# A three-part decoder on eight cores: the inputs' remainders on POOL, feed-forward normalisation in PSUM, one rotary product, new engine orders

### What does this kernel compute?

```python
def reference(x, ctx_2048, mask, ...):
    x = x + attention_with_relative_positions(layernorm(x))      # 8 heads of 128
    x = x + cross_attention(ctx_2048, layernorm(x), mask, mask)  # 8 heads of 16
    x = x + six_layers(layernorm(x))
    return x                                                     # (32, 128, 128) f32

def six_layers(x):
    for i in range(6):                                   # 128 wide, 16 heads of 64
        x = attn_layer(shift_tokens(x), ...) + x
        x = ffn_layer(shift_tokens(x), ...) + x
    return x

def shift_tokens(t):
    a, s = jnp.split(t, 2, -1)
    s = jnp.pad(s, ((0, 0), (1, 0), (0, 0)))[:, :-1]
    return jnp.concatenate([a, s], -1)

def attn_layer(x, Wqkv, qs, ksc, Wo):
    q, k, v = heads(x @ Wqkv)
    q = l2norm(q) * qs
    k = l2norm(k) * ksc
    q = q * cos * scale + rotate_half(q) * sin * scale
    k = k * cos / scale + rotate_half(k) * sin / scale
    return local_attention(q, k, v) @ Wo                 # softmax over a band of 32 back

def ffn_layer(x, g, bln, W1, b1, W2, b2):
    mu = x.mean(-1, keepdims=True)
    var = ((x - mu) ** 2).mean(-1, keepdims=True)
    xn = (x - mu) / jnp.sqrt(var + 1e-05) * g + bln
    a, gate = jnp.split(xn @ W1 + b1, 2, -1)
    return a * gelu(gate) @ W2 + b2
```

### What was edited?

Five things change.

- `rest_inputs` (the remainder `xs_lo`) goes from DVE to POOL.
- The centred rows of the feed-forward normalisation are no longer copied to SBUF with the gain (`xcg`): ACT only squares them, the variance goes to the other half of the PSUM bank, and DVE multiplies the centred rows by gain and inverse deviation from PSUM into PSUM. ACT's shift and DVE's remainder read that.
- The two rotary products of a unit become one DVE instruction of 128 x 1024 that reads the projection twice through a broadcast; the swap of the halves of a head moves from DVE's write to POOL's read in `add_rotated`.
- The rotary tables of a layer are one POOL instruction of 128 x 256 in place of 128 x 128 and 128 x 512.
- The orders of PE, ACT, DVE and POOL are written anew, for the passage and for the turn.

```diff
-        own_crossed = sb("own_crossed", [128, 2, 4, 2 * G, DL])
-        own = own_crossed[:, 0]
-        crossed = own_crossed[:, 1]
-        rot_tab = sb("rot_tab", [128, 2, 2, DL])
-        rot_x = sb("rot_x", [128, 2, 2 * G, DL])
+        own_crossed = sb("own_crossed", [128, 4, 2, 2 * G, DL])
+        rot_tab = sb("rot_tab", [128, 2, 2, 2, DL])
...
-        def swapped(t):
-            return t.rearrange("p h (s n) -> p h s n", s=2)[:, :, ::-1, :]
+        def halves(t):
+            return t.rearrange("p h (s n) -> p h s n", s=2)
...
             def variance(f):
-                pe.wait_ge(Fm["xcg"], f + 1)
-                nc.tensor.matmul(ffn_ps[0], mean_w[:, :], xsq[:, f % PAIRS, :], start=True, stop=True).then_inc(Fm["var"], 1)
+                pe.wait_ge(Fm["xsq"], f + 1)
+                nc.tensor.matmul(ffn_ps[1], mean_w[:, :], xsq[:, f % PAIRS, :], start=True, stop=True).then_inc(Fm["var"], 1)
...
             def square_centred(f):
-                if f == 0:
-                    act.wait_ge(Fm["vec_in"], 16 * FFN_VECS)
                 act.wait_ge(Fm["centre"], f + 1)
-                nc.scalar.activation(xsq[:, f % PAIRS, :], ffn_ps[0], ACT.Square)
-                nc.scalar.activation(xcg[:, f % PAIRS, :], ffn_ps[0], ACT.Copy, scale=ffn_vecs[:, 0, f // PAIRS:f // PAIRS + 1]).then_inc(Fm["xcg"], 1)
+                nc.scalar.activation(xsq[:, f % PAIRS, :], ffn_ps[0], ACT.Square).then_inc(Fm["xsq"], 1)

             def inverse_deviation(f):
                 act.wait_ge(Fm["var"], f + 1)
-                nc.scalar.activation(rstd[:, f % PAIRS, :], ffn_ps[0], ACT.Ln, bias=eps_col[:, 0:1], scale=1.0).then_inc(Fm["log"], 1)
+                nc.scalar.activation(rstd[:, f % PAIRS, :], ffn_ps[1], ACT.Ln, bias=eps_col[:, 0:1], scale=1.0).then_inc(Fm["log"], 1)
...
             def shift_normed(f):
                 act.wait_ge(Fm["xg"], f + 1)
-                nc.scalar.activation(xn_hi[:, f % PAIRS, :], xg[:, f % PAIRS, :], ACT.Identity, bias=shift, scale=1.0).then_inc(Fm["xn_hi"], 1)
+                nc.scalar.activation(xn_hi[:, f % PAIRS, :], ffn_ps[1], ACT.Identity, bias=shift, scale=1.0).then_inc(Fm["xn_hi"], 1)
...
             def rotate(n):
                 table = layer_of_unit(n) % 2
-                nc.vector.tensor_tensor(own[:, n % 4, :, :].rearrange("p (a h) n -> p a h n", a=2), banks[n % 2][:, :].rearrange("p (a h n) -> p a h n", a=2, h=G),
-                                        rot_tab[:, table, :, :].unsqueeze(2).to_broadcast([128, 2, G, DL]), ALU.mult)
-                nc.vector.tensor_tensor(swapped(crossed[:, n % 4, :, :]), banks[n % 2][:, :].rearrange("p (h s n) -> p h s n", h=2 * G, s=2),
-                                        rot_x[:, table, :, :].rearrange("p h (s n) -> p h s n", s=2), ALU.mult).then_inc(L["own_crossed"], 1)
+                nc.vector.tensor_tensor(own_crossed[:, n % 4, :, :, :].rearrange("p c (a h) n -> p c a h n", a=2),
+                                        banks[n % 2][:, :].rearrange("p (a h n) -> p a h n", a=2, h=G).unsqueeze(1).to_broadcast([128, 2, 2, G, DL]),
+                                        rot_tab[:, table, :, :, :].unsqueeze(3).to_broadcast([128, 2, 2, G, DL]), ALU.mult).then_inc(L["own_crossed"], 1)
...
             def scale_normed(f):
                 dve.wait_ge(Fm["rstd"], f + 1)
-                nc.vector.tensor_tensor(xg[:, f % PAIRS, :], xcg[:, f % PAIRS, :], rstd[:, f % PAIRS, :], ALU.mult).then_inc(Fm["xg"], 1)
+                nc.vector.scalar_tensor_tensor(ffn_ps[1], ffn_ps[0], ffn_vecs[:, 0, f // PAIRS:f // PAIRS + 1], rstd[:, f % PAIRS, :], ALU.mult, ALU.mult).then_inc(Fm["xg"], 1)
...
             def rest_normed(f):
                 dve.wait_ge(Fm["xn_hi"], f + 1)
-                nc.vector.scalar_tensor_tensor(xn_lo[:, f % PAIRS, :], xg[:, f % PAIRS, :], ffn_vecs[:, 1, f // PAIRS:f // PAIRS + 1], xn_hi[:, f % PAIRS, :].bitcast(F32), ALU.add, ALU.subtract).then_inc(Fm["xn"], 1)
+                nc.vector.scalar_tensor_tensor(xn_lo[:, f % PAIRS, :], ffn_ps[1], ffn_vecs[:, 1, f // PAIRS:f // PAIRS + 1], xn_hi[:, f % PAIRS, :].bitcast(F32), ALU.add, ALU.subtract).then_inc(Fm["xn"], 1)
...
-            def rest_inputs(m):
-                dve.wait_ge(L["xs_hi"], m + 1)
-                nc.vector.tensor_tensor(xs_lo[:, m % B, :], shifted(m % B, 1).rearrange("p a n -> p (a n)"), xs_hi[:, m % B, :].bitcast(F32), ALU.subtract).then_inc(L["xs"], 1)
...
+            def rest_inputs(m):
+                pool.wait_ge(L["xs_hi"], m + 1)
+                nc.gpsimd.tensor_tensor(xs_lo[:, m % B, :], shifted(m % B, 1).rearrange("p a n -> p (a n)"), xs_hi[:, m % B, :].bitcast(F32), ALU.subtract).then_inc(L["xs"], 1)
...
             def add_rotated(n):
-                nc.gpsimd.tensor_tensor(rot[:, n % 4, :, :], own[:, n % 4, :, :], crossed[:, n % 4, :, :], ALU.add).then_inc(L["rot0"], 1)
+                nc.gpsimd.tensor_tensor(halves(rot[:, n % 4, :, :]), halves(own_crossed[:, n % 4, 0, :, :]),
+                                        halves(own_crossed[:, n % 4, 1, :, :])[:, :, ::-1, :], ALU.add).then_inc(L["rot0"], 1)
...
             # rotary(l), on POOL
-                nc.gpsimd.tensor_tensor(rot_tab[:, l % 2, :, :], rot_base[:, 0:2, :], qk_scl[:, l, :, :], ALU.mult)
-                nc.gpsimd.tensor_tensor(rot_x[:, l % 2, :, :].rearrange("p (a h) n -> p a h n", a=2), rot_base[:, 2:4, :].unsqueeze(2).to_broadcast([128, 2, G, DL]),
-                                        qk_scl[:, l, :, :].unsqueeze(2).to_broadcast([128, 2, G, DL]), ALU.mult).then_inc(L["tab"], 1)
+                nc.gpsimd.tensor_tensor(rot_tab[:, l % 2, :, :, :], rot_base[:, :, :].rearrange("p (c a) n -> p c a n", c=2),
+                                        qk_scl[:, l, :, :].unsqueeze(1).to_broadcast([128, 2, 2, DL]), ALU.mult).then_inc(L["tab"], 1)
...
             # POOL's order of a turn, (stage, kind, which, lag), its part around rest_inputs
-                (add_rotated, UNIT, 6, 1), (next_rotary, LATER_LAYER, 0, 2), (clamp, TWO_UNITS, 3, 1), (rest_groups[3], LATER_LAYER, 0, 2),
-                (scale_probs, UNIT, 3, 1), (norm_rotated, UNIT, 6, 1), (add_rotated, UNIT, 7, 1), (scale_probs, UNIT, 4, 1),
-                (norm_rotated, UNIT, 7, 1), (add_rotated, UNIT, 0, 0), (clamp, TWO_UNITS, 0, 0), (scale_probs, UNIT, 5, 1),
-                (rest_groups[4], LATER_LAYER, 0, 2), (norm_rotated, UNIT, 0, 0), (add_rotated, UNIT, 1, 0), (rest_groups[0], LATER_LAYER, 0, 1),
+                (rest_groups[3], LATER_LAYER, 0, 3), (scale_probs, UNIT, 3, 2), (norm_rotated, UNIT, 6, 2), (rest_inputs, BATCH, 0, 1),
+                (add_rotated, UNIT, 7, 2), (scale_probs, UNIT, 4, 2), (norm_rotated, UNIT, 7, 2), (add_rotated, UNIT, 0, 1),
+                (clamp, TWO_UNITS, 0, 1), (scale_probs, UNIT, 5, 2), (norm_rotated, UNIT, 0, 1), (rest_inputs, BATCH, 1, 1),
+                (add_rotated, UNIT, 1, 1), (rest_groups[0], LATER_LAYER, 0, 2), (rest_groups[4], LATER_LAYER, 0, 3), (scale_probs, UNIT, 6, 2),
...
             # DVE's order of a turn, its part around the feed-forward step
-                (add_attention, FFN, 0, 2), (inverse_sums, UNIT, 0, 1), (rotate, UNIT, 5, 1),
-                (inverse_sums, UNIT, 1, 1), (largest, UNIT, 2, 1), (sum_squares, UNIT, 6, 1), (scale_normed, FFN, 0, 2), (largest, UNIT, 3, 1),
-                (rest_normed, FFN, 0, 2), (keep_probs, UNIT, 0, 1), (rotate, UNIT, 6, 1), (inverse_sums, UNIT, 2, 1), (keep_probs, UNIT, 1, 1),
-                (largest, UNIT, 4, 1), (gated_last, FFN, 0, 2), (sum_squares, UNIT, 7, 1), (gated, FFN, 0, 2), (rotate, UNIT, 7, 1),
+                (add_attention, FFN, 0, 2), (rotate, UNIT, 5, 1), (inverse_sums, UNIT, 1, 1), (largest, UNIT, 2, 1), (sum_squares, UNIT, 6, 1),
+                (scale_normed, FFN, 0, 2), (keep_probs, UNIT, 0, 1), (rest_normed, FFN, 0, 2), (inverse_sums, UNIT, 2, 1), (largest, UNIT, 3, 1),
+                (keep_probs, UNIT, 1, 1), (rotate, UNIT, 6, 1), (sum_squares, UNIT, 7, 1), (gated_last, FFN, 0, 2), (largest, UNIT, 4, 1),
+                (gated, FFN, 0, 2), (inverse_sums, UNIT, 3, 1),
...
```

More of the change, by code:

```diff
@@ L188, in build @@
         Fm = {n: sem("f_" + n) for n in (
[L189 removed]
+            "w1_in w2_in_even w2_in_odd vec_in w1_hi w1_split centre xsq var log rstd xg xn_hi xn gates last values gelu u y_mm z").split()}
         O = {n: sem("o_" + n) for n in "copied T_mm added stored".split()}
@@ L1157, in stream_tensor @@
             first = [
[L1158 to L1165, removed]
+                (scores0, 0), (scores0, 1), (scores0, 2), (turn_probs0, 0), (attend0, 0), (scores0, 3), (turn_probs0, 1), (turn_tokens2, 0),
+                (queries2, 0), (attend0, 1), (scores2, 0), (turn_probs0, 2), (attend0, 2), (turn_tokens2, 1), (turn_probs2, 0), (queries2, 1),
+                (scores2, 1), (attend2, 0), (turn_probs0, 3), (turn_update, 0), (turn_tokens2, 2), (project2, 0), (attend0, 3), (turn_probs2, 1),
```

(64 more changed lines are left out.)

33 lines of the change are left out of this document (7 added, 26 removed).

### Where does the old version spend its time?

The page is one execution under the profiler, slowest core; times in us unless marked ns, Lnnn a source line. Parts: engine busy times, 40 slices in busy tenths (PEclk is TensorE's granted clock), DMA queues, the critical chain, the costliest instruction groups (busy, mean ns, idle before and its releaser), DMA issues.

```text
span 631.8 us, 13378 instructions; the slowest of 8 cores (626.3 to 631.8 us)
## 1 busy us (share of the span) xinstructions
PE 543.0 (86%) x4032; PEld 425.3 (67%) x4032; DVE 474.1 (75%) x1569; ACT 467.2 (74%) x1502; POOL 428.4 (68%) x438
## 2 busy tenths in 40 slices
PE   0799927688989999999999999998999989999955
PEld 0567627566767777777777767776777767777743
DVE  1455504558888889988889988889988889898722
ACT  0323226546889979899898998989988998998943
POOL 3410042415899987999879998799987998878610
PEclk9989976888899999999999999999999999999996
DMA  8604567100030300013100130001300111000000
GB/s 203 150 2 121 113 143 115 1 2 2 20 98 18 101 19 18 19 32 87 35 2 19 35 101 19 2 18 34 102 19 1 35 52 50 1 3 2 2 1 17
DMA packets 38674, 28.60 MB, mean 45 GB/s; under 512 B 12042, under 2 KB 33996, under 8 KB 38604
## 3 DMA queue, kind: packets, MB, share of 16 engines
q1 hardware_dynamic: 33628, 24.13, 15.2%
q10 hardware_dynamic: 4672, 3.09, 1.9%
q0 software_dynamic: 304, 0.53, 0.7%
HBM read 23.30 MB, written 4.44 MB: 44 GB/s over the span
## 4 chain that ended last, share of the span: by engine, by line
PE 53%; ACT 18%; DVE 10%; issue 7%; DMA 5%; POOL 4%; ACTq 3%; SPq 0%; DVEq 0%; POOLq 0%
PE bank L309 7%; PE bank L1090 5%; ACT p L1218 5%; PE bank L311 5%; PE bank_pair L1055 5%; PE bank L310 5%; PE bank L1065 5%; PE bank L1078 4%; PE bank L1042 4%; DMA pos_scratch<-pos_sb 3%; ACTq L1554 3%; PE bank L1145 3%; PE bank L344 3%; ACT qkT L1213 2%; DVE uf L1378 2%
## 5 line engine op out<-in xcount | busy, mean ns | idle before, releaser
L1218 ACT ACTIVATE p<-p,mx 128x128 f32<-128x128 f32 x384 | 149.0, 391 | 15.8 <-DVE mx L1330 15.7
L1438 POOL TENSOR_TENSOR p<-p,ri 128x512 f32<-128x512 f32 x96 | 99.9, 1041 | 48.1 <-DVE ri L1353 47.2
L1450 POOL TENSOR_TENSOR rot<-own_crossed 128x512 f32<-128x512 f32 x96 | 125.5, 1307 | 1.4 <-DVE own_crossed L1348 0.7
L1455 POOL TENSOR_TENSOR rot<-rot,rn 128x512 f32<-128x512 f32 x96 | 102.8, 1074 | 9.5 <-ACT rn L1207 7.4
L1330 DVE CUSTOM_DVE_ANT_0 p<-bank_pair,band_f 128x128 f32<-128x128 f32 x384 | 88.1, 285 | 7.0 <-issue 5.7
L1359 DVE COPY pTl<-bank 128x512 f32<-128x512 f32 x96 | 65.0, 678 | 17.9 <-PE bank L1065 17.9
L1218 ACT ACTIVATION_READ_ACCUMULATOR p<-p,mx 128x1 f32 x384 | 72.8, 190 | 0.0
L1055 PE MATMUL bank_pair<-qkT 64*128 64x128 f32 x768 | 69.4, 299 | 1.6 <-ACT qkT L1213 1.3
L1055 PEld LDWEIGHTS bank_pair<-qkT 64*128 64x128 f32 x768 | 51.3, 188 | 26.9 <-issue 22.6
L1346 DVE TENSOR_TENSOR own_crossed<-bank,rot_tab 128x512 f32<-128x512 f32 x96 | 65.7, 684 | 3.6 <-ACT sq L1199 3.3
L1348 DVE TENSOR_TENSOR own_crossed<-bank,rot_x 128x512 f32<-128x512 f32 x96 | 65.2, 680 | 0.0
(11 more groups left out here) (235 smaller groups left out, 1216.1 us busy)
## 6 DMA issues: line engine op xcount, KB each, us to landing
wqkv_raw<-in_L_ffn_Wqkv SPq DMA_DIRECT2D x36, 256.0 KB, 2.7
pos_scratch<-pos_sb SPq DMA_DIRECT2D x8, 510.0 KB, 8.0
wo<-in_L_ffn_Wo SPq DMA_DIRECT2D x6, 512.0 KB, 5.4
sc<-pos_scratch SPq DMA_DIRECT2D x8, 256.0 KB, 5.6
w_raw<-in_L_ffn_W SPq DMA_DIRECT2D x6, 341.0 KB, 3.9
w<-in_L_ffn_W SPq DMA_DIRECT2D x6, 128.0 KB
wq_raw<-in_L_attn_w_qs ACTq DMA_DIRECT2D x2, 256.0 KB, 5.2
wk_raw<-in_L_attn_w_ks ACTq DMA_DIRECT2D x2, 256.0 KB, 4.5
```

The source lines that it names most:

```text
L1218: last = nc.scalar.activation(p[:, n % 5, h, :], p[:, n % 5, h, :], ACT.Exp, bias=mx[:, n % 5, h:h + 1], scale=-1.0, accum_out=psums[:, n ...
L1438: nc.gpsimd.tensor_tensor(p[:, n % 5, :, :], p[:, n % 5, :, :], ri[:, n % 5, :].unsqueeze(2).to_broadcast([128, G, T]), ALU.mult).then_inc ...
L1450: nc.gpsimd.tensor_tensor(rot[:, n % 4, :, :], own[:, n % 4, :, :], crossed[:, n % 4, :, :], ALU.add).then_inc(L["rot0"], 1)
L1455: nc.gpsimd.tensor_tensor(rot[:, n % 4, :, :], rot[:, n % 4, :, :], rn[:, n // 2 % 4, n % 2, :].unsqueeze(2).to_broadcast([128, 2 * G, DL] ...
```

### What were the times without the change?

| | us |
|---|---|
| median of three runs | 635.95 (635.73 to 638.21) |
| profiled execution, its own time | 633.59 |
| its span on the slowest core | 631.8 (cores 626.3 to 631.8) |
| PE busy in the span | 543.0 (86%) |
| DVE busy | 474.1 (75%) |
| ACT busy | 467.2 (74%) |
| POOL busy | 428.4 (68%) |
| stretch 0 to 200 us, PE busy | 150.1 |
| stretch 600 to 632 us, PE busy | 17.4 |

### What was predicted before the run?

PE, with about 6 idle us in 100, was taken as the bound. Savings of 1.8 us a turn made 21 us over 12 turns; about half, 10 us, was kept, giving 626 us, range 613 to 638.

### Faster or slower?

The edit saved 2.7% of the run time.

The changed kernel takes 619.87 us (median of four, 618.04 to 623.73) against 637.08 us before, measured beside it. The ratio is 0.9726, 95% interval 0.9691 to 0.9761: 2.7% faster, about 17.4 us. (Medians here are of all executions, ratios leave disturbed ones out; where the two disagree the ratio is used.)

A forecast was written before the change was run, and what follows sets the result against it.

The forecast's parts named there:

- Bound: In the six layers PE, busy 93.9 of 100 us, can give back about 6, some 2.3 us of a 38 us turn.
- Terms of the sum: Savings counted on the chain of waits in each turn: 1.8 us a turn, 21 us over 12 turns.
- The last term: An input remainder moved from DVE to POOL: about 0.7 us a turn off the chain.
- The other three: In the normalisation, per turn: ACT's copy with the gain 0.47 us, the remainder about 0.4, the scaling 0.2.
- the halving: Of the 21 us summed over 12 turns only about half, 10 us, was kept as the expected gain.
- other chains close behind: Other chains of waits run close behind the shortened one; one of three reasons to keep about half, 10 us.
- POOL's queue: The new POOL stage, the input remainders, waits in POOL's queue; one of three reasons to keep about half.
- banks that wait for DVE: Projection banks still wait for DVE after the change; one of three reasons to keep about half.
- The rival: POOL's 96 sums read swapped halves 0.3 us slower each, delaying the transposes: about 645 us; slower by over 0.5% had 0.13.

### Why was the forecast right in direction and short in size?

The main cause of the measured 17.4 us (2.7%): DVE instructions with both inputs in SBUF no longer stand in PE's way while POOL works. The operations of the change alone, in the orders of the kernel before, took 619.2 us, as the whole change did (619.9 us). The attention's residual sum on DVE comes once a turn, so the time from the first to the last, eleven turns, shows the steps, as the mean of the eight cores: 411.6 us before, 403.4 with the input remainders alone moved to POOL, 395.1 with all operations changed in the old orders, 394.2 with the new orders too. So the moved remainders gave 8.2 us, the normalisation in PSUM with the merged rotary product 8.3, and the orders 0.9. The moved stage's own 0.29 us on DVE is no longer spent there either; but where PE stood 0.91 us behind one that had waited, the wait for POOL was 1.1 us, enough by itself.

Of the 8.3 us the greater part is the normalisation. From the start of a turn's residual sum (the second of its pair) to the end of the normalisation's remainder went by 7.09 and 6.14 us in alternate turns before, and 5.83 us in each turn with the new operations in the old orders; that is 0.74 us less on the mean, as much as a turn lost (36.6 to 35.9 us). The 0.95 us between alternate turns are one remainder that waited for POOL. Taken back out of the changed kernel alone, the normalisation cost 4.4 to 10.2 us in the eleven turns, by core, and the merged product 1.9 us. Of the four operations only the input remainders were also tried alone in the old orders.

- **Bound.** The forecast said that PE had 6 idle us in 100 to give, and no more. That held: 6.1 became 2.3, and a turn went from 37.4 to 35.8 us.
- **Terms of the sum.** It counted per turn 0.47 us for ACT's copy with the gain, 0.4 for the normalisation's remainder, 0.2 for the scaling and 0.7 for an input remainder, 21 us in twelve turns. The last term was met: the moved remainders gave 8.2 us in eleven turns, 0.75 a turn. The other three together gave 0.74 of 1.07. The remainder and the scaling brought what was counted (0.42 and 0.24 us less for the instruction on the mean), but without the copy the inverse deviation was ready only 0.26 us earlier (3.42 in place of 3.68 us after the residual sum), and of the 0.50 us that were won by the end of the scaling 0.30 were left at the end of ACT's shift behind it. So 17.4 of 21 us came.
- **The step that failed** is the halving. It took off 11 us for other chains close behind, for POOL's queue and for banks that wait for DVE; the runs show about 4, and those lie in the normalisation's terms. Between 200 and 600 us PE waits nowhere for an input remainder in the changed kernel, and its wait for rotary products, 8.2 us before, is gone. That wait had been counted as a chain close behind; it was the same cost seen one stage later, since the slow remainder stood right ahead of the rotary products on DVE. The likeliest time of 626 us was therefore 6 us too high, inside its range.
- **Mean of a mixture.** The forecast used 0.85 us as the stage's cost on DVE and gave no reason why inputs in SBUF should cost more; POOL's part is nowhere in it. No instruction took 0.85 us: between 200 and 600 us the trace has eleven of 0.28 to 0.46 us, most of which waited 0.15 us for the end of a POOL instruction, and nine of 1.25 to 1.43 us, which waited out a whole one, and these were the second of their turn. The one on the chain was worth more than the mean, the other less. That 0.7 us for one stage came out so close is therefore in part luck.
- **The rival** (POOL reading swapped halves more slowly, 645 us) did not come: the sum took 1284 ns with the halves swapped and 1311 ns with whole rows. The remainder on POOL took 0.44 us, estimated at 0.35 to 0.4, and the merged rotary product 1.22 us, estimated at 1.28.
- **The orders** were given no price. As part of this change they were worth next to nothing: old and new orders gave 619.2 and 619.9 us with the new operations, and 395.1 and 394.2 us in the eleven turns. But an order can cost far more than any term of the sum. The moved stage three places later in POOL's queue made PE wait 31 us for it between 200 and 600 us, and the kernel took 677.0 us. The new orders with the old operations took 669.6 us or more: they set a scaling of two SBUF inputs against four POOL instructions in a row, it took 4.87 us in place of 0.42 in every second turn, and PE stood 4.25 us each time and then worked at a granted clock of 0.50. With the scaling's first input in PSUM, 484 ns on the mean, the same orders lose nothing.
- **The parts** taken out of the changed kernel cost 12.4, 8.4 and 3.3 us, 24 in sum and more than the 17.4 that all gave. In the eleven turns they cost 8.0, 6.8 (the mean of the cores) and 1.9 us, 16.7 in sum, which is near the 17.4 there. The rest of the 24 is what the input remainders on DVE cost in the passage ahead of the turns, some 4 us, and chance: the slowest core sets the time, and three cores of eight had one scaling that waited 4.8 us.

What decides between one POOL instruction and four is open. In the kernel before, an input remainder got in after one. The scaling of two SBUF inputs in the new orders started 0.5 us into the first of the same four POOL instructions in every second turn: with the old operations it waited out all four nearly every time (39 of 40 over the cores), with the normalisation alone put back mostly one, and all four three times. No kernel was run with POOL kept out of SBUF. That POOL causes the wait rests on three things: the slowed instructions end a fixed 0.15 or 0.28 us after one of POOL's; the wait is gone where one input is in PSUM, beside running POOL instructions (the normalisation's remainder takes 485 ns at most after and 1445 ns before); and PE's time comes back with each step that removes it.

### What carries over to other kernels?

Before you price an instruction by its mean, look at its minimum, median and maximum. If a DVE instruction with two SBUF inputs is several times its minimum, look at what POOL does in that moment: put one input into PSUM, or give the work to POOL, and count the stages behind it on DVE as part of the gain. When a stage moves to another engine's fixed order, place it where its input becomes ready in the trace; here three places too late cost 58 us, six times the 9.1 us that the move was worth.

### What did the runs show of the hardware beyond the forecast?

- A DVE product of 128 x 256 with both inputs in SBUF took 0.42 us alone and up to 4.95 us against POOL instructions back to back. The Trainium skill, SBUF — State Buffer, "SBUF: two separate sides", says that whichever of DVE and GpSimd starts first has the shared pair of ports for its whole instruction and that the other blocks. The waits for one instruction agree; the waits of over 4 us lasted for four, and there the measurement decides.
- Such a DVE instruction, once it has waited, ends 0.15 us (128 columns) or 0.28 us (256 columns) after the end of a POOL instruction. In a trace this is how to tell that wait from a slow instruction.
- POOL took 1.28 us for 128 x 512 with two full inputs, in whole rows as with the second input's halves in reversed order, and 1.04 us with the second input broadcast.
- A DVE product of 128 x 1024 read from PSUM through a broadcast took 1217 ns, two of 128 x 512 took 0.68 us each with starts 0.60 us apart, 1.28 us together: merging saves 0.06 us.
- After 4 us without a matmul PE's granted clock was 0.50 in the next 3 us and 0.69 in the 4 us behind them (the old operations in the new orders).
